# Zero products between the heads of a first softmax pass, and a fourth bank for the last experts

## The edit

A table `WARM` gives a number of zero products for each of the 16 slots of the first pass (104 in all), and `warm(h)` puts them at the end of the slot into a bank that is free at that time, behind a wait for its last reader where there is one. Four and three more stand around the gelus of the first group of heads; between those of the second group a part of the products with the values is moved forward. In the last stage the up products take four banks in turn instead of three, the down products move to other banks, and TensorE runs three up products ahead instead of two.

```diff
--- before.py
+++ after.py
@@ -71,6 +71,7 @@
 K1_BANK = (0, 1, 4, 5)
 LOG_T_MIN, LOG_T_MAX = -2.302585092994046, 2.302585092994046
 MASKED = 1e30
+WARM = (10, 6, 6, 4, 6, 4, 4, 12, 9, 8, 9, 5, 5, 5, 5, 6)
 E = 2.718281828459045
 PASSES = ((0, 0), (1, 0), (0, 1))
 
@@ -688,6 +689,17 @@
         pe.wait_ge(s["e2_ready"], H0)
         pe.wait_ge(s["wqkv_split"], 3)
         product(nc, ps[:, K1_BANK[m], :], lambda p: t["wkvp"][p][:, m * P:(m + 1) * P], lambda p: t["LTp"][p][:, 0:SK]).then_inc(s["k1_mm"], 1)
+
+    def warm(h):
+
+        if h == CT_STEP + 1:
+            pe.wait_ge(s["ct_out"], 1)
+        if h == V_STEP + 1:
+            pe.wait_ge(s["v_out"], 1)
+        if h == V_STEP + 3:
+            pe.wait_ge(s["k_whole"], QUADS - 1)
+        bank = 7 if h <= CT_STEP else 6 if h <= V_STEP or h > V_STEP + 2 else 5
+        keep_busy(nc, t, WARM[h], bank)
 
     pe.wait_ge(s["zeros_set"], 1)
     keep_busy(nc, t, 16, 1)
@@ -720,22 +732,26 @@
             temperature1(0)
         if h == GH + 3:
 
+            keep_busy(nc, t, 4, 6)
             temperature2(0)
+            keep_busy(nc, t, 3, 6)
             temperature3(0)
         if LAG <= h < H0 - 1:
             score2(h - LAG)
+        warm(h)
 
     g = ALONE
     maxima_transpose(1)
     values(0, range(1))
     temperature1(1)
     score2_pair(g)
+    values(0, range(1, 2))
     temperature2(1)
+    values(0, range(2, KT))
     temperature3(1)
 
     score2(g + 2)
     values1(0)
-    values(0, range(1, KT))
     score2(g + 3)
 
     for k in range(1, QUADS - 1):
@@ -1603,8 +1619,8 @@
 
 
 PLACE = [E1, *range(E1)]
-NHID = 3
-DOWN1_BANKS = (3, 4, 5, 7)
+NHID, NSILU = 4, 3
+DOWN1_BANKS = (4, 5, 7, 6)
 
 
 def down1_bank(e):
@@ -1645,17 +1661,19 @@
 
     def down(e):
         pe.wait_ge(s["hid_ready"], e + 1)
+        if e == DOWN1_BANKS.index(6):
+            pe.wait_ge(s["shifted1"], 1)
         if e >= len(DOWN1_BANKS):
             pe.wait_ge(s["z_added"], e - len(DOWN1_BANKS) + 1)
         for i in range(QT):
             mm = nc.tensor.matmul(ps[:, down1_bank(e), i * P:(i + 1) * P], t["hid"][e % NHID][:, i * P:(i + 1) * P], t["wd"][:, PLACE[e], :],
                                   start=True, stop=True)
         mm.then_inc(s["z_mm"], 1)
-    up(0)
-    up(1)
+    for e in range(NHID - 1):
+        up(e)
     for e in range(NE1):
-        if e + 2 < NE1:
-            up(e + 2)
+        if e + NHID - 1 < NE1:
+            up(e + NHID - 1)
         down(e)
 
 
@@ -1671,9 +1689,9 @@
     load_table(nc, t, ACT.Silu, 10)
     for e in range(NE1):
         act.wait_ge(s["u_mm"], e + 1)
-        if e >= NHID:
-            act.wait_ge(s["hid_ready"], e - NHID + 1)
-        nc.scalar.activation(t["hid"][NHID + e % NHID], ps[:, e % NHID, 0:SQ], ACT.Silu).then_inc(s["silu"], 1)
+        if e >= NSILU:
+            act.wait_ge(s["hid_ready"], e - NSILU + 1)
+        nc.scalar.activation(t["hid"][NHID + e % NSILU], ps[:, e % NHID, 0:SQ], ACT.Silu).then_inc(s["silu"], 1)
 
 
 def experts1_vector(dve, st, nc, t, s):
@@ -1690,7 +1708,7 @@
         dve.wait_ge(s["silu"], e + 1)
         if e >= NHID:
             dve.wait_ge(s["z_mm"], e - NHID + 1)
-        nc.vector.tensor_tensor(t["hid"][e % NHID], t["hid"][NHID + e % NHID], ps[:, e % NHID, SQ:2 * SQ], ALU.mult).then_inc(s["hid_ready"], 1)
+        nc.vector.tensor_tensor(t["hid"][e % NHID], t["hid"][NHID + e % NSILU], ps[:, e % NHID, SQ:2 * SQ], ALU.mult).then_inc(s["hid_ready"], 1)
 
     def add(e):
         dve.wait_ge(s["z_mm"], e + 1)
```

## The computation

```python
qk = jnp.einsum('bhqd,bhkd->bhqk', Q, K)             # 16 heads of width 8, 256 queries, 512 keys
scores = qk / math.sqrt(dk)
mean_sim = scores.mean(axis=(-2, -1))
max_sim = scores.max(axis=-1).mean(axis=-1)
probs = jax.nn.softmax(scores, axis=-1)              # first pass: only its variance is used
entropy_proxy = jnp.var(probs, axis=-1, ddof=1).mean(axis=-1)
feats = jnp.stack([mean_sim, max_sim, entropy_proxy], axis=-1)
hidden = jax.nn.gelu(_linear(feats, w1, b1), approximate=False)
hidden = jax.nn.gelu(_linear(hidden, w2, b2), approximate=False)
t = jnp.exp(jnp.clip(_linear(hidden, w3, b3), LOG_T_MIN, LOG_T_MAX))[..., None]
attn = jax.nn.softmax(qk / (2.0 * t), axis=-1)       # second pass, one temperature per head
out = jnp.einsum('bhqk,bhkd->bhqd', attn, V)
...
for e in range(E):                                   # last experts: 8 of them and a shared one
    y_e = (silu(x @ w1[e]) * (x @ w3[e])) @ w2[e]
```

## The kernel as it stood

| | |
|---|---|
| time, median of 3 runs | 196.58 us (195.75 to 197.48) |
| time of the profiled execution | 196.12 us |
| its span on the slowest core (core 4) | 194.3 us |
| spans of cores 0 to 7 | 190.3, 191.3, 192.0, 191.4, 194.3, 194.1, 192.0, 191.5 us |
| mean granted TensorE clock, cores 0 to 7 | 0.864, 0.864, 0.866, 0.866, 0.839, 0.838, 0.857, 0.857 |
| busy on core 4: TensorE, VectorE, ScalarE, GpSimd | 88%, 59%, 60%, 23% of the span |
| first pass on core 4 (first row minimum to last exponential) | 13.7 to 57.5 us |
| granted clock 0.50 throughout on core 4 | 17 to 76 us |

### One profiled run, no edit

One profiled execution on the slowest core, in us unless ns is written; L12 is line 12 of the kernel. 1 busy time (PEld: TensorE's weight loads), 2 busy tenths in 40 slices (PEclk: granted clock), 3 DMA queues, 4 the chain that ended last, 5 costly groups with the idle time before them and its releaser, 6 DMA issues.

```text
span 194.3 us, 2984 instructions; the slowest of 8 cores (190.3 to 194.3 us)
## 1 busy us (share of the span) xinstructions
PE 171.8 (88%) x1065; PEld 118.3 (61%) x1065; DVE 115.3 (59%) x307; ACT 115.8 (60%) x218; POOL 44.0 (23%) x49
## 2 busy tenths in 40 slices
PE   7966999757458999998999999999899999999793
PEld 2413354335236555564999998688777676646692
DVE  0499987899993220029331415497866757373884
ACT  3429795877896865946636366647776565415530
POOL 4022582489933000000384411000000000000000
PEclk9996555555555555999999999999999999999998
DMA  6869900000000600037650000025200000000000
GB/s 131 245 156 317 366 24 0 2 5 0 0 0 3 241 2 3 0 116 273 144 108 0 0 0 3 3 54 135 54 3 0 0 3 0 0 3 2 0 0 27
DMA packets 4118, 11.78 MB, mean 61 GB/s; under 512 B 488, under 2 KB 1800, under 8 KB 3464
## 3 DMA queue, kind: packets, MB, share of 16 engines
q1 hardware_dynamic: 3816, 10.80, 19.1%
q10 hardware_dynamic: 288, 0.80, 1.6%
HBM read 9.09 MB, written 0.13 MB: 47 GB/s over the span
## 4 chain that ended last, share of the span: by engine, by line
PE 64%; DVE 13%; ACT 12%; DMA 4%; issue 4%; POOL 1%; ACTq 0%; DVEq 0%; POOLq 0%
PE ps L105 16%; PE ps L1110 7%; PE ps L1372 6%; PE ps L662 6%; ACT e1all L852 4%; PE ps L1349 4%; DMA queries<-in_queries 4%; PE ps L574 4%; PE ps L624 4%; PE ps L116 4%; DVE minv L994 2%; PE ps L538 2%; PE ps L1336 2%; DVE bst L1034 2%; PE ps L1337 1%
## 5 line engine op out<-in xcount | busy, mean ns | idle before, releaser
L574 PE MATMUL ps<-K,Q 24*128 24x512 f32 x32 | 17.7, 672 | 8.3 <-ACT e1all L852 7.2
L852 ACT ACTIVATE e1all<-ps,minv 128x512 f32<-128x512 f32 x32 | 20.2, 691 | 6.7 <-DVE minv L994 6.5
L105 PE MATMUL ps<-XnTp,W1p 128*128 128x256 f32 x150 | 22.0, 291 | 0.6 <-ACT XnTp L1139 0.5
L1438 ACT ACTIVATE e1all<-e1all,mn 128x768 f32<-128x768 f32 x16 | 15.0, 937 | 11.5 <-DVE mn L1529 11.3
L1034 DVE BATCH_NORM_STATS2 bst<-e1all 128x6 f32<-128x512 f32 x32 | 20.5, 681 | 1.2 <-ACT e1all L852 1.1
L994 DVE TENSOR_REDUCE minv<-ps 128x2 f32<-128x1024 f32 x16 | 19.3, 1219 | 2.6 <-PE ps L574 2.6
L116 PE MATMUL ps<-zeros 128*128 128x512 bf16 x75 | 19.8, 412 | 1.2 <-DVE zeros L953 1.2
L105 PEld LDWEIGHTS ps<-XnTp,W1p 128*128 128x128 f32 x150 | 18.9, 189 | 1.7 <-ACT XnTp L1139 1.0
L1145 ACT ACTIVATE e1all<-ps,late 128x256 f32<-128x256 f32 x32 | 12.5, 472 | 10.1 <-PE ps L105 10.1
L574 PEld LDWEIGHTS ps<-K,Q 24*128 24x128 f32 x32 | 7.3, 291 | 16.6 <-ACT e1all L852 11.6
L438 POOL TENSOR_TENSOR W1p<-W1raw,W1p 128x512 fp32r<-128x512 f32 (+1 forms) x10 | 15.5, 1545 | 0.8
(11 more groups left out here) (221 smaller groups left out, 322.8 us busy)
## 6 DMA issues: line engine op xcount, KB each, us to landing
W1raw<-in_eW SPq DMA_DIRECT2D x2, 1024.0 KB, 17.3
W<-in_eW SPq DMA_DIRECT2D x2, 1024.0 KB, 13.7
W1raw<-in_up SPq DMA_DIRECT2D x1, 1152.0 KB, 6.1
e1all<-in_wod SPq DMA_DIRECT2D x1, 832.0 KB, 9.6
e2all<-in_wqkv SPq DMA_DIRECT2D x1, 768.0 KB, 11.6
Kc<-e2all SPq DMA_DIRECT2D x2, 384.0 KB, 4.4
keys<-in_keys ACTq DMA_DIRECT2D x1, 516.5 KB, 6.2
Kc<-Kc SPq DMA_DIRECT2D x1, 384.0 KB, 3.9
```

The costliest lines, as they stand in the source:

```text
L105: mm = nc.tensor.matmul(out, lhsT(i), rhs(j), start=(n == 0), stop=(n == len(PASSES) - 1))
L574: mm = nc.tensor.matmul(ps[:, 2 * (h % 2) + q, :], t["Q1"][base:base + ROWS, quad, q * P:(q + 1) * P], t["K1"][base:base + ROWS, quad, :], ...
L852: a = nc.scalar.activation(t["e1"][h % NE1ST][:, q, :], ps[:, 2 * (h % 2) + q, :], ACT.Exp, scale=-1.0, bias=t["minv"][h // GH][:, h % SID ...
L1438: nc.scalar.activation(e, e, ACT.Exp, scale=-1.0, bias=t["mn"][:, u % 2:u % 2 + 1], accum_out=t["den1"][:, u:u + 1]).then_inc(s["e_ready"], 1)
```

## Expected

VectorE was taken to limit the first softmax pass, and ScalarE to set the pace from its end. Gains of 2 + 5.5 + 0.4 - 1.3 = 6.6 us gave 190.0 us, between 187.0 and 195.0 us.

## Measured

The kernel now needs 5.2% more time.

The kernel after took 205.77 us (median of 4 runs, 204.5 to 206.58) against 196.17 us before (4 runs): a ratio of 1.0515, with a 95% interval of 1.0415 to 1.0615. It is slower by 5%. The ratios here count the runs in the chip's faster state alone, the medians all runs. The profiled run took 205.96 us. Its cores span 201.0 to 204.2 us, with core 7 the slowest. Their mean granted clock is 0.916 to 0.933, against 0.838 to 0.866 before. So TensorE ran longer at 2.4 GHz, and the kernel became slower all the same.

What follows compares the result with a forecast made beforehand.

Steps and rivals of the forecast that it cites:

- VectorE loses 2 us of its waits for scores: First softmax pass: if the clock holds, VectorE loses most of its 2.6 us of waiting for scores, say 2 us.
- 1.3 us for zeros that stand ahead of real products: Loss set against the gains: 1.3 us for zeros ahead of real products in TensorE's order.
- the zeros of a slot, eight of them, and its scores fit into the 2.58 us that VectorE needs per head: First pass: eight zeros take 1.8 us at full clock; with scores at half their length that fits into 2.58 us.
- the zeros hold the clock at 2.4 GHz through the pass: First pass: condition for the 2 us gain; the granted clock had stood at 0.5 from about 17 us on.
- The other way that was named: Clock falls on one core, zeros 0.43 us, 4.8 us per head, about 203 us; slower by over 1% got 0.13.
- 5.5 us in the second pass: Second pass, ScalarE setting the pace: core 4 gains the 4 us core 0 already has, and some 1.5 us more.
- 0.4 us for the fourth bank: Last stage: one up product pair of 0.72 us moves into the routing wait; VectorE nearly as full, so 0.4 us.

## Review

### Why the prediction was wrong

The kernel went from 196.17 to 205.77 us (ratio 1.0515, 1.0415 to 1.0615), where 190.0 us was forecast. The main cause: the 21 zero products that the change puts into slots 12 to 15 of the first pass stand in TensorE's order behind a wait and ahead of work that is ready, or nearly so, and that the other engines wait for. Ten of them stand between the second-pass scores of one head and the first-pass scores of another, which are free to run as soon as the former are released. There they lengthen each slot's chain of scores, row minimum and exponential. The other eleven stand between the last scores and the transposition of the second group's maxima, the first step to that group's temperatures, which began 3.3 to 4.2 us after its last row minimum was there. Slots 12 to 15 took 14.6 to 15.5 us instead of 7.2; on the slowest core the ten cost 3.8 us and the eleven 4.5. With the 21 and the five of slot 11 left out the stretch took 7.2 us again. With all zeros kept, but the 21 put ahead of the waits for the second-pass exponentials, it took 6.4 us, and the kernel 199.75 us, 6.0 us less.

Step by step:

- **VectorE loses 2 us of its waits for scores: right where the zeros had room.** Slots 0 to 7 became 2.3 us shorter: the clock held, and the scores of a head take 0.73 us at 2.4 GHz instead of 1.22. With only the zeros of those slots kept, slots 0 to 11 took 33.4 to 34.1 us against 36.4 before.
- **1.3 us for zeros that stand ahead of real products: this term failed.** It was some 10 us. Slots 8 to 11 lost 3.35 us at full clock, since nine, eight and nine zeros stood ahead of scores, and seven more ahead of the tiny products around the gelus; with these 33 left out, and the late ones too, slots 0 to 11 took 3.4 to 4.1 us less. Slots 12 to 15 lost 7.4 to 8.3 us, of which 1.4 to 1.6 us came back in the next stretch; moving their zeros alone saved 6.0 us. The step that failed is that the zeros of a slot, eight of them, and its scores fit into the 2.58 us that VectorE needs per head, and so cost almost nothing. That compares TensorE's load with VectorE's, as if work that fits in a period could stand anywhere in it. TensorE works through its list in order, and from slot 12 on the scores of a second head are free to run when a release lets those of the first go; the zeros between them are waited for in full. With eleven zeros more in the wait ahead of slot 12's scores, which held the clock at 1.00 on two cores throughout, slots 12 to 15 still took 10.4 us there, although the load fitted.
- **The forecast stood on the condition that the zeros hold the clock at 2.4 GHz through the pass: they did not.** It held through slots 0 to 11. Then TensorE waited for the first exponentials of the second pass, idle for 2.5 us, with the zeros behind that wait, and the clock went from 1.00 to 0.50. From there each zero took 0.44 us instead of 0.22, and the stretch went from the 10.4 us that it takes at full clock to 14.6 to 15.5. The fall alone costs little there: with the late zeros left out the clock fell as well, and the stretch took 7.2 us, against 6.4 at full clock with the zeros moved. It is the zeros, doubled in length, that make it expensive. The other way that was named, 203 us by a clock that falls on one core, zeros of 0.43 us and 4.8 us per head, was nearly this (4.2 to 4.4 us from one slot's second-pass scores to the next's on the slowest core); what was wrong is that slower by over 1% got 13 chances in 100, and that the fall was thought to strike one core, where all eight had it. The wait stands in the trace before, where TensorE was idle for 1.67 us and then 1.19 us in just these slots, and it is the same on all cores (1.64 to 1.67 us, and 1.19).
- **5.5 us in the second pass: not gained.** The forecast took the clock, once held through the first pass, for held in the second. The second group's temperature became 1.6 to 2.0 us shorter, but 1.4 to 1.6 us of that only because its transposition came so late that the variances were ready. The clock fell once more at 73 to 77 us, on the slowest core in a wait of 1.46 us, and the rest of the second pass took 23.4 to 24.6 us, against 19.0 to 22.5 before. Part of that is that some of the products with the values stand further forward, between the gelus of the second group, which the prediction did not price at all. With no zeros but this move and the fourth bank the kernel took 199.31 us against 197.11; with the zeros well placed, putting the products back took 3.85 us off (199.75 to 195.90). Why the move costs so much is open; these runs show only that the clock came back later with it, and, on one core, that the loss lies where the clock was still at 0.50. In every run the clock stood at 0.50 for a part of the second pass, so what that pass would gain at full clock throughout is not shown.
- **0.4 us for the fourth bank: right in direction**, it was 0.6 us (11.4 to 10.8 us in the last experts, in every kernel that had it). That it moves a pair of up products into the routing wait was not tested.

On the clock's levels: the Trainium skill, page "TensorE: Matmul & The Clock Gate", Part 1, gives 426.7 and 215.7 ns from one product of 512 columns to the next at the two levels. This trace agrees: 4.80 us for eleven zeros at 0.50 (0.44 us), 5.72 us for 26 at 1.00 (0.22 us).

### What to carry to other kernels

Work that only keeps an engine busy belongs ahead of a wait that is idle anyway, and no more of it than the wait lasts: the last eleven zeros, ahead of the transposition, took 4.8 us where its row minimum was there after 0.5 us. It never belongs between a semaphore's release and the instructions that it releases. The same number of zeros cost 7.4 to 8.3 us behind such waits at half clock, some 3 to 4 us at full clock, and nothing ahead of them. To judge such filling, follow what one release sets free and in which order the engine comes to it; that the load fits into the period does not decide it. A clock that falls also doubles the filling, so look first for the longest wait in the stretch: here the clock fell in or right behind a wait of 2.5 us, and with eleven zeros in that wait it lasted through the stretch on two cores and fell only 8 to 9 us behind its start on six. No run joins the early zeros alone, the late ones ahead of their waits and the values products in their old place; what that would take is open.

### What was not expected of the hardware

Two groups of score products on different rows of the array run side by side when nothing stands between them. With the zeros ahead of the wait, four products of one head's second-pass scores and two of another's first-pass scores took 0.73 us together (51.93 to 52.66 us at full clock), and either group alone takes 0.73 us; with zeros between, they come one after the other. The groups read 24 and 25 rows, which by the code start at rows 64 and 32. In the kernel after, two groups also follow each other with nothing between (56.38 to 58.45 us, 1.22 and 1.05 us at half clock), but one after the other; by the code both start at row 64. No run varied the rows alone. The Trainium skill, page "TensorEngine Tiling (Array Packing)", section "Tiling Modes", says that tiles of the array work independently and can run products in parallel, and the trace agrees with it by these numbers.

The mean granted clock rose from 0.84 to 0.87 before to 0.92 to 0.93 after, while the time rose by 5%, and the kernel at 195.90 us, with a clock of 0.954 to 0.973, is no faster than the one before. The mean clock is no measure of what the clock costs: at 0.50 without zeros, slots 12 to 15 took 7.2 us; at 1.00, 6.4 us with the zeros well placed and 10.4 us with them badly placed.
